# First feature range for eight tiles at once, spread products, paired last transposes, and part of one tile loaded by rows of eight

## What was changed

It does four things. In buffer 1, range 0 (blocks 0 to 29) is multiplied for all eight tiles at once; the products of tiles 0 to 3 on the other 50 blocks are five steps of ten blocks. The last 32 blocks of buffer 0 (`KEPT`) are multiplied in four parts, each after some of buffer 1's pieces are transposed, and the small layers of the first output half work on 32 partitions and 128 columns. In the last range two tiles are transposed by one instruction. For tile 0 of wfts, the last 16 blocks (512 elements, 2 KB of each row) are loaded by 16 loads of eight rows: eight of them bring rows 0 to 63 in place, and eight bring rows 64 to 127 to partitions 0 to 63 of another tile, `moved`; both are transposed on their own, and 16 more products of 32 columns add the moved rows.

```diff
--- before.py
+++ after.py
@@ -26,6 +26,13 @@
 HALF_B = HALF_F // Q
 
 
+LOW, LOW_STEP = 8, 4
+LOW_BLOCKS = 16
+LOW_FIRST = BLOCKS - LOW_BLOCKS
+HALF_P = P // 2
+LOW_STARTS = [q * Q + r for q in range(HALF_P // Q) for r in range(LOW_STEP)]
+
+
 HALF_T = TILES // 2
 HALVES = ((0, 40), (40, 40))
 RANGES = ((0, 30), (30, 20), (50, 15), (65, 10), (75, 5))
@@ -34,16 +41,20 @@
 FIRST_PIECES = 2 * HALF_T - 1
 
 
-SPREAD = ((0, 20), (20, 20), (40, 20), (60, 10), (70, 10))
+
+FIRST_BLOCKS = RANGES[0][1]
+KEPT = ((1, 48, 8), (3, 56, 8), (4, 64, 8), (5, 72, 8))
+SPREAD = ((30, 10), (40, 10), (50, 10), (60, 10), (70, 10))
 STEPS = (*((FIRST_PIECES - 1 + i, first, blocks, 0, HALF_T) for i, (first, blocks) in enumerate(SPREAD)),
-         *((FIRST_PIECES + (i + 1) * HALF_T, first, blocks, HALF_T, HALF_T)
-           for i, (first, blocks) in enumerate(RANGES)))
-
-FIRST_DONE = len(SPREAD) - 1
+         (FIRST_PIECES + HALF_T, 0, FIRST_BLOCKS, 0, TILES),
+         *((FIRST_PIECES + (i + 2) * HALF_T, first, blocks, HALF_T, HALF_T)
+           for i, (first, blocks) in enumerate(RANGES[1:])))
+
+FIRST_DONE = len(SPREAD)
 X1_FIRST, X2_FIRST, Y_FIRST = range(FIRST_DONE + 2, FIRST_DONE + 5)
 
 
-AHEAD_B, AHEAD_T = 24, 6
+AHEAD_B, AHEAD_T = 16, 6
 
 W_SPLIT = 8
 W_BLOCKS = BLOCKS // W_SPLIT
...
@@ -116,12 +128,13 @@
         mixed = [sb(f"mixed{s}", [P, N]) for s in range(SIDES)]
         w_sums = sb("w_sums", [P, N])
         b_sums = sb("b_sums", [P, N // 2])
-        x1_raw = sb("x1_raw", [P, GN])
-        x2_raw = sb("x2_raw", [P, GN])
-        y_raw = sb("y_raw", [PAIRS, GN])
-        x1 = [sb(f"x1_{h}", [P, GN]) for h in range(2)]
-        x2 = [sb(f"x2_{h}", [P, GN]) for h in range(2)]
-        y_out = [sb(f"y_out{h}", [PAIRS, GN]) for h in range(2)]
+
+        x1_raw = sb("x1_raw", [Q, N // 2])
+        x2_raw = sb("x2_raw", [Q, N // 2])
+        y_raw = sb("y_raw", [NQ, N // 2])
+        x1 = [sb("x1_0", [Q, N // 2]), sb("x1_1", [P, GN])]
+        x2 = [sb("x2_0", [Q, N // 2]), sb("x2_1", [P, GN])]
+        y_out = [sb("y_out0", [NQ, N // 2]), sb("y_out1", [PAIRS, GN])]
 
         acc = [ps(f"acc{s}", [P, 512]) for s in range(SIDES)]
         p_cols = ps("p_cols", [P, 512])
...
@@ -199,10 +220,19 @@
         @block.sync
         def _(sp):
             for half in range(2):
-                part = slice(half * HALF_F, (half + 1) * HALF_F)
+                part = slice(half * HALF_F, HALF_F if half == 0 else LOW_FIRST * Q)
                 sp.dma_start(rows[0][:, 0, part], feats[0][:, 0, part]).then_inc(first_loaded[half], 16)
             for t in range(1, TILES):
                 sp.dma_start(rows[t // HALF_T][:, t % HALF_T], feats[0][:, t]).then_inc(row_loaded[t - 1], 16)
+                if t == 2:
+                    for p in LOW_STARTS:
+                        own = slice(p, p + (LOW - 1) * LOW_STEP + 1, LOW_STEP)
+                        sp.dma_start(rows[0][own, 0, low_part], feats[0][own, 0, low_part]).then_inc(low_loaded, 16)
+                if t == 3:
+                    for p in LOW_STARTS:
+                        own = slice(p, p + (LOW - 1) * LOW_STEP + 1, LOW_STEP)
+                        other = slice(HALF_P + p, HALF_P + p + (LOW - 1) * LOW_STEP + 1, LOW_STEP)
+                        sp.dma_start(moved[own], feats[0][other, 0, low_part]).then_inc(moved_loaded, 16)
             sp.wait_ge(unit_done, 1)
             for t in range(TILES):
                 sp.dma_start(raw[0][:, t], feats[1][:, t, 0:HALF_F]).then_inc(loaded[t], 16)
@@ -218,9 +248,11 @@
 
         @block.gpsimd
         def _(pool):
+            nc.gpsimd.memset(rows[0][HALF_P:P, 0, low_part], 0.0).then_inc(upper_zeroed, 1)
             nc.gpsimd.memset(one_row[:], 1.0).then_inc(row_set, 1)
 
             nc.gpsimd.memset(part_row[:], 1.0 / NQ).then_inc(row_set, 1)
+            pool.wait_ge(upper_zeroed, 1)
             nc.gpsimd.memset(w_diag[:], 0.0).then_inc(diag_zeroed, 1)
 
             pool.wait_ge(mix_ready, 2)
@@ -235,7 +267,7 @@
             nc.gpsimd.tensor_scalar(x2[0][:], x2_raw[:], 0.0, 1.0, ALU.max, ALU.min).then_inc(x2_first_ready, 1)
             pool.wait_ge(cols_ready, 1)
             pool.wait_ge(y_first_copied, 1)
-            nc.gpsimd.tensor_scalar(y_out[0][:], y_raw[:], cols[0:PAIRS, C_L2B:C_L2B + 1], None,
+            nc.gpsimd.tensor_scalar(y_out[0][:], y_raw[:], cols[0:NQ, C_L2B:C_L2B + 1], None,
                                     ALU.add).then_inc(y_first_ready, 1)
 
         @block.scalar
@@ -258,13 +290,13 @@
             act.wait_ge(first_summed, 1)
             nc.scalar.copy(b_sums[:], acc[1][:, 0:N // 2]).then_inc(first_copied, 1)
             act.wait_ge(x1_first_sum, 1)
-            nc.scalar.copy(x1_raw[:], p_x1[0][:, 0:GN]).then_inc(x1_first_copied, 1)
+            nc.scalar.copy(x1_raw[:], p_x1[0][0:Q, 0:N // 2]).then_inc(x1_first_copied, 1)
             act.wait_ge(x2_first_sum, 1)
-            nc.scalar.copy(x2_raw[:], p_x2[0][:, 0:GN]).then_inc(x2_first_copied, 1)
+            nc.scalar.copy(x2_raw[:], p_x2[0][0:Q, 0:N // 2]).then_inc(x2_first_copied, 1)
             act.wait_ge(y_first_sum, 1)
-            nc.scalar.copy(y_raw[:], p_y[0][0:PAIRS, 0:GN]).then_inc(y_first_copied, 1)
+            nc.scalar.copy(y_raw[:], p_y[0][0:NQ, 0:N // 2]).then_inc(y_first_copied, 1)
             act.wait_ge(y_first_ready, 1)
-            act.dma_start(halves[0], y_out[0][:]).then_inc(first_stored, 16)
+            act.dma_start(first_out, y_out[0][:].rearrange("q (t r) -> q t r", r=Q)).then_inc(first_stored, 16)
 
         @block.vector
         def _(dve):
@@ -304,8 +336,16 @@
                         dve.wait_ge(first_loaded[half], 16)
                     elif half == 0:
                         dve.wait_ge(row_loaded[t - 1], 16)
-                    part = rows[t // HALF_T][:, t % HALF_T, half * HALF_F:(half + 1) * HALF_F]
+                    end = LOW_FIRST * Q if t == 0 and half == 1 else (half + 1) * HALF_F
+                    part = rows[t // HALF_T][:, t % HALF_T, half * HALF_F:end]
                     nc.vector.transpose(part, part).then_inc(rows_turned, 1)
+                if t == 2:
+                    dve.wait_ge(low_loaded, 16 * len(LOW_STARTS))
+                    part = rows[0][0:HALF_P, 0, low_part]
+                    nc.vector.transpose(part, part).then_inc(low_turned, 1)
+                if t == 3:
+                    dve.wait_ge(moved_loaded, 16 * len(LOW_STARTS))
+                    nc.vector.transpose(moved[:], moved[:]).then_inc(moved_turned, 1)
             for t in range(TILES):
                 dve.wait_ge(loaded[t], 16)
                 if t < TILES - 1:
@@ -313,9 +353,16 @@
                 else:
                     turn(0, 0, HALF_B // 2, t).then_inc(tiles_turned, 1)
                     turn(0, HALF_B // 2, HALF_B // 2, t).then_inc(tiles_turned, 1)
-            for i, piece in enumerate(PIECES):
+            for i, piece in enumerate(PIECES[:-HALF_T]):
                 dve.wait_ge(tail_loaded[i], 16)
                 turn(1, *piece).then_inc(tail_turned, 1)
+
+            for i in range(len(PIECES) - HALF_T, len(PIECES), 2):
+                dve.wait_ge(tail_loaded[i], 16)
+                dve.wait_ge(tail_loaded[i + 1], 16)
+                first, blocks, tile = PIECES[i]
+                part = raw[1][:, tile:tile + 2, first * Q:(first + blocks) * Q]
+                nc.vector.transpose(part, part).then_inc(tail_turned, 2)
 
             dve.wait_ge(b_summed, 1)
             dve.wait_ge(mix_ready, 2)
@@ -350,11 +397,12 @@
                 nc.tensor.matmul(acc[side][:, 0:N], ftb_all[:].rearrange("k a m -> k (a m)"), part_row[:],
                                  start=True, stop=False)
 
-            def add_l1_bias(h):
-                nc.tensor.matmul(p_x2[h][:, 0:GN], l1b_all[:].rearrange("k a m -> k (a m)"), one_row[:, 0:GN],
-                                 start=True, stop=False)
-
-            add_l1_bias(1)
+            def add_l1_bias_first():
+                nc.tensor.matmul(p_x2[0][0:Q, 0:N // 2], l1b_all[:, 0:NQ].rearrange("k a m -> k (a m)"),
+                                 one_row[:, 0:N // 2], start=True, stop=False)
+
+            nc.tensor.matmul(p_x2[1][:, 0:GN], l1b_all[:].rearrange("k a m -> k (a m)"), one_row[:, 0:GN],
+                             start=True, stop=False)
 
             def multiply_rows(group, half):
                 for b in range(half * HALF_B, (half + 1) * HALF_B):
@@ -366,6 +414,14 @@
                         start=False, stop=b >= BLOCKS - NQ, skip_group_check=group > 0)
                 return done
 
+
+            def multiply_moved():
+                weights = w_diag[0:HALF_P].rearrange("p b q s o -> p (b q s o)")
+                for b in range(LOW_FIRST, BLOCKS):
+                    j = b % NQ
+                    nc.tensor.matmul(acc[0][j * Q:(j + 1) * Q, 0:Q], weights[:, b * Q - Q // 2:b * Q + Q // 2],
+                                     moved[:, (b - LOW_FIRST) * Q:(b - LOW_FIRST + 1) * Q], start=False, stop=False)
+
```

(94 more changed lines are left out.)

## The computation

```python
# wfts, bfts: [1024, 5120] f32; ft_w: [4, 5120]; l1_w: [8, 8]; l2_w: [1, 8]
w = einsum('bf,of->bo', wfts, ft_w) + ft_b
b = einsum('bf,of->bo', bfts, ft_w) + ft_b
acc = stm * concatenate([w, b], 1) + (1.0 - stm) * concatenate([b, w], 1)
l1_x = clip(acc, 0, 1)
l2_x = clip(einsum('bi,oi->bo', l1_x, l1_w) + l1_b, 0, 1)
y = einsum('bi,oi->bo', l2_x, l2_w) + l2_b          # [1024, 1]
```

## The kernel as it stood

| | |
|---|---|
| measured time, median | 111.39 us |
| profiled execution: its own time, its span | 111.68 us, 109.9 us |
| VectorE busy | 93.9 us (85%) |
| TensorE matmul busy | 52.0 us (47%) |
| ScalarE, GpSimd busy | 13.8 us, 7.2 us |
| the loads' queue | 6368 packets, 41.95 MB, 92.5% of 16 engines' span |
| DMA rate, 20 to 30 us | 428 GB/s |
| granted TensorE clock, 80 to 90 us | 1.00 |
| granted TensorE clock, 91 to 93 us | 0.50 |
| granted TensorE clock, 97 to 99 us | 1.00 |

### Profiler output for the unedited kernel

How to read it: one execution, slowest core, us unless ns; L and a number is a source line. 1 busy time by engine, 2 the same in 40 slices (tenths; PEclk the granted TensorE clock), 3 DMA queues, 4 the chain that set the end, 5 groups by cost and what they waited for, 6 DMA issues and landing times.

```text
span 109.9 us, 2652 instructions
## 1 busy us (share of the span) xinstructions
PE 52.0 (47%) x1236; PEld 43.7 (40%) x1236; DVE 93.9 (85%) x65; ACT 13.8 (13%) x18; POOL 7.2 (7%) x12
## 2 busy tenths in 40 slices
PE   0087000000069967000029995502989705998771
PEld 0085000000069956000029994401646305988550
DVE  0269949899898957989899999999999999999941
ACT  4269993000000000000000000100000000001000
POOL 8900000000000000000000000020000000001020
PEclk9999999999999999755555599975599985589999
DMA  4999999999999999999999999999999999999500
GB/s 66 382 417 473 417 425 455 388 462 425 417 455 388 461 425 410 453 388 421 425 429 425 412 425 408 425 435 417 412 412 412 412 412 402 396 398 381 192 1 1
DMA packets 6458, 42.20 MB, mean 384 GB/s; under 512 B 784, under 2 KB 2320, under 8 KB 4144
## 3 DMA queue, kind: packets, MB, share of 16 engines
q1 hardware_dynamic: 6368, 41.95, 92.5%
q10 hardware_dynamic: 80, 0.10, 0.4%
HBM read 42.04 MB, written 0.00 MB: 383 GB/s over the span
## 4 chain that ended last, share of the span: by engine, by line
DMA 55%; PE 24%; DVE 12%; SPq 3%; issue 3%; ACT 0%
DMA raw<-wfts 45%; PE acc L372 11%; PE acc L362 11%; DMA raw<-bfts 10%; DVE raw L299 9%; SPq L205 3%; DVE raw L308 3%; SPq L203 1%; PE p_x L398 0%; PE p_l1w L354 0%; PE p_x L405 0%; DVE mixed L322 0%; ACT b_sums L259 0%; PE p_y L412 0%; DVE y_out L330 0%
## 5 line engine op out<-in xcount | busy, mean ns | idle before, releaser
L308 DVE STREAM_TRANSPOSE raw<-raw 128x2560 f32<-128x2560 f32 x16 | 44.6, 2824 | 6.1 <-DMA raw<-wfts 6.1
L299 DVE STREAM_TRANSPOSE raw<-raw 128x2560 f32<-128x2560 f32 (+6 forms) x36 | 45.2, 1325 | 0.2 <-DMA raw<-bfts 0.2
L362 PE MATMUL acc<-raw,w_diag 128*32 128x128 f32 x640 | 23.0, 314 | 37.5 <-DVE raw L308 34.8
L362 PEld LDWEIGHTS acc<-raw,w_diag 128*32 128x32 f32 x640 | 21.7, 129 | 38.7 <-issue 24.2
L372 PE MATMUL acc<-raw,w_diag 128*32 128x128 f32 (+3 forms) x528 | 23.3, 339 | 11.5 <-DVE raw L299 10.3
L372 PEld LDWEIGHTS acc<-raw,w_diag 128*32 128x32 f32 x528 | 17.1, 127 | 17.1 <-DVE raw L299 11.5
L254 ACT COPY w_diag<-w_cols 32x640 f32<-32x640 f32 x8 | 10.4, 1344 | 1.1 <-DVE w_cols L277 1.1
L257 ACT COPY w_sums<-acc 128x256 f32<-128x256 f32 x1 | 0.4, 372 | 53.4 <-PE acc L362 53.4
L228 POOL TENSOR_TENSOR mixed<-w_sums,mix 128x256 f32<-128x256 f32 x1 | 0.7, 728 | 65.7 <-ACT w_sums L257 65.7
L272 DVE COPY to_all<-small 32x128 f32<-32x128 f32 x1 | 0.7, 710 | 4.9 <-DMA small<-params 4.9
L224 POOL MEMSET w_diag<- 128x5120 f32 x1 | 4.4, 4354 | 0.0
(11 more groups left out here) (46 smaller groups left out, 14.6 us busy)
## 6 DMA issues: line engine op xcount, KB each, us to landing
raw<-wfts SPq DMA_DIRECT2D x7, 2560.0 KB, 30.9
raw<-bfts SPq DMA_DIRECT2D x9, 1280.0 KB, 20.8
raw<-bfts SPq DMA_DIRECT2D x6, 640.0 KB, 15.1
raw<-wfts SPq DMA_DIRECT2D x2, 1280.0 KB, 7.5
raw<-bfts SPq DMA_DIRECT2D x4, 480.0 KB, 17.4
raw<-bfts SPq DMA_DIRECT2D x4, 320.0 KB, 15.0
raw<-bfts SPq DMA_DIRECT2D x4, 240.0 KB, 12.2
raw<-bfts SPq DMA_DIRECT2D x4, 160.0 KB, 9.3
```

Source lines behind the costliest of these rows:

```text
L299: return nc.vector.transpose(part, part)
L308: nc.vector.transpose(part, part).then_inc(rows_turned, 1)
L362: done = nc.tensor.matmul(acc[0][j * Q:(j + 1) * Q, group * HALF_T * Q:(group + 1) * HALF_T * Q], w_diag[:, b].rearrange("p q s o -> p (q ...
```

## Expected

DMA engines were taken to bound the kernel up to about 102 us, VectorE close behind, with TensorE lagging at the end. Terms -0.5, -0.26 and -0.3 us were summed to -1.0 us: 110.4 us, range 109.6 to 111.5.

## Measured

The edit cost 1.8% of the run time.

The changed kernel took 113.45 us (median of six, 113.33 to 113.85) against 111.56 us before: ratio 1.0179, 95% interval 1.0156 to 1.0202. The forecast was 110.4 us, 1.0 us faster; the kernel became 1.9 us slower.

A forecast was written before the change was run, and what follows sets the result against it.

The forecast's parts named there:

- 256 KB by loads of eight rows, taken as a gain of 0.3 us from evening out the engines: Tile 0's small loads: on early-ending engines, late ones lose 16 KB each, about 0.6 us; -0.3 us taken.
- About half the engines end a microsecond early, so they have room: DMA shares after about 102 us (0.71, 0.48, 0.07): about half the sixteen engines work roughly a microsecond longer than the others.
- The backlog of TensorE at the end goes, -0.5 us: Merged first range and spread work: after the last transpose only about ten instructions remain, 0.4 us for 0.94, so -0.5 us.
- Paired transposes, -0.26 us: Last range on VectorE: four transposes of 301 ns become two of about 469 ns, 1.20 becomes 0.94 us, -0.26 us.
- VectorE's two extra transposes are absorbed: Two small transposes add 0.7 us to VectorE early, where it waits about 0.5 us for each tile.
- The strongest way to be slower, half clock in the 256-column pass, 112.6 us: Sparse TensorE, half clock near 97.5: pass up to 6.8 instead of 3.4 us, about 112.6 us; slower given 0.13.

## Review

### Why the prediction was wrong

The forecast was 1.0 us faster (110.4 us, range 109.6 to 111.5), and the kernel became 1.9 us slower (113.45 us, ratio 1.0179). There are two main causes, and each is shown by a run that takes it away. The small loads: with tile 0 loaded as before, and the rest of the change kept, the kernel took 112.45 us, so they cost 1.0 us. The form of the first half's small layers: with these back on 128 partitions as well, it took 111.71 us, another 0.6 to 0.7 us (ratios to the kernel before of 1.0085 and 1.0028). What was left, 0.28% (interval 0.10 to 0.45%), is the rest of the change together: merged and spread products and paired transposes brought no gain. In the profile of that last run TensorE ended 0.69 us after the last transpose instead of 0.94, but the pairs took 0.39 us more than the four single transposes before.

- *256 KB by loads of eight rows, taken as a gain of 0.3 us from evening out the engines.* This step failed, in sign too: the loads cost 1.0 us. The sum priced the bytes that the late engines lose and put no price on what the others get. In the changed kernel the first piece of buffer 1 landed at 82.90 instead of 81.93 us, and with the loads alone added to the kernel before it landed at 82.89 and the kernel took 112.5 us. In the load behind the small ones, eight engines were 0.7 to 1.0 us later than before; about 0.6 us of that is their 16 KB more of bytes (an estimate, at 1/16 of 428 GB/s), the rest a cost of the loads. That such loads have a cost beyond their bytes is clearer with eight loads of sixteen rows to their own partitions, which give every engine the bytes it had before: all sixteen engines were 0.8 to 0.9 us late in that load, and the kernel took 113.24 us. So neither moving rows nor using half the engines is needed for the loss. From tile 2 to tile 3, with four such loads between, the ninth completions were 6.88 us apart (21.30 to 28.18) where 6.10 is a tile's time in the kernel before (21.86 to 27.96), 0.19 us for each 32 KB. At the 428 GB/s of the large loads it would be 0.08.

  The trace's packets show that little of this was lost in the 2 KB packets themselves: they took 84 ns (median), for 77 ns by their bytes. The 20 KB packets right behind each group of four small loads took 1.14 and 1.17 us (medians), where such a packet otherwise takes 0.77. The Trainium skill, "DMA: Bandwidth & Descriptors", section "Specifications", gives 512 B as the least transfer for line rate. The packets' own times agree, since these 2 KB packets came near the rate; the loss stands behind them. Small packets are not dear by themselves either: in the kernel before, the last loads bring 80 KB each in rows of 640 B, and their ninth completions were 0.21 to 0.23 us apart, for 0.19 by the bytes. Why the packet behind loads of one row for each engine is held up stays open.
- *About half the engines end a microsecond early, so they have room.* The reading of the DMA shares at the end (0.71, 0.48, 0.07) was right as a picture of the end and wrong as a picture of the time at which the small loads run. At 34 us, all completions of a tile lay within 0.53 us (33.81 to 34.34). The spread came later: by 54 us (tile 7) two engines were 1.4 and 1.8 us behind the median, and in the last load, at 104 us, eight ended 1.2 to 1.6 us after the seventh. The engines fall behind one at a time, each close after a load of code (a 16 KB packet of the profile's instruction queue, on one engine): code loads began at 37.7 and 44.2 us, and the next tiles to complete, at 42 and 48 us, had one and then two late engines. For the changed kernel the queues from 64 to 66 us (packets, MB, share of 16 engines) show one of 3.2% of 16 times 2 us, 1.0 us:

```profile
q1 hardware_dynamic: 90, 0.82, 98.8%
q8 instruction: 1, 0.02, 3.2%
```

The changed kernel's last row tile did land 0.5 us earlier, at 53.66 us. But with eight engines already late, later code loads found late ones: between 63 and 68 us the last completion went from 62.91 to 67.42, 4.5 us for a load that otherwise takes 3.1. Where they fall wasn't chosen by anyone, and with the loads alone the last row tile landed at 55.12 us.
- *The backlog of TensorE at the end goes, -0.5 us.* The products shrank as forecast (60 instructions of 256 columns took 3.65 us for an estimated 3.4), but TensorE's end didn't come nearer to VectorE's: 1.44 us after the last transpose instead of 0.94. The merged range can start only when all eight tiles are there, so the first half was summed at 102.09 instead of 98.85 us (0.97 us of this is the later landing), and its small layers, which stand between the last ranges in TensorE's order, were not ready. The diff also put them on 32 partitions: GpSimd's two clips took 0.63 us each where they had taken 0.32, ScalarE's copies 0.26 for 0.19. The forecast left this part of the diff out of its sum. With the loads undone, the old form and the merged range together, the first half was summed at 101.2 us and TensorE no longer waited for its layers, so the form on 32 partitions is what turned the late sum into a loss. There TensorE ended 0.69 us after the last transpose, a gain of 0.25 and not 0.5 us: the last ten instructions took 0.64 us for an estimated 0.4. Whether the new form costs anything where the sum is early is not shown.
- *Paired transposes, -0.26 us.* This term was wrong in sign. Each of the two took 0.49 us for an estimated 0.47, but the four single ones had not cost four times 0.301 us: they overlap, and from the end of the transpose before them to their own end 0.90 us passed (104.20 to 105.11). With the pairs it was 1.16 us in the changed kernel (105.10 to 106.26), with an idle stretch of 0.25 us in front of them for which the trace names no releaser, and 1.29 us in the run of 111.71 us (104.29 to 105.58), with 0.39 us idle between the two. In the changed kernel this was off the path, since TensorE was waiting for GpSimd. It was on the path in the run of 111.71 us, and what the gap is stays open; pairs weren't run alone.
- *VectorE's two extra transposes are absorbed.* Right: 0.66 us each, and the last row tile's transposes began at 53.69 us, right at its landing.
- *The strongest way to be slower, half clock in the 256-column pass, 112.6 us.* It didn't happen: the granted clock was 1.00 from 88 to 108 us, and the pass took 3.65 us and not 6.8. From 90 to 96 us that is better than in the kernel before, which had 0.50 there. That the kernel became slower at all, as this rival had it, came about in another way.

### What to carry to other kernels

A load counts by its last engine. Before evening out the engines' ends, look at how their completions lie at the time when the extra work will run, and price each small load from a measured one, not from its bytes.

Where an in-order engine has side work between the steps of the main path, the side chain's length on the other engines is part of the main path as soon as its start moves later. Keep its operands wide in partitions and short in columns, or put it where the main path waits anyway.

### What the runs showed of the hardware

- A load of one 2 KB row for each of sixteen engines, queued between 2.6 MB loads, took 0.15 to 0.19 us (ninth completions 28.18 to 34.87 and 21.30 to 28.18 us, less 6.10, by four), about twice its bytes' share of 0.08. The 2 KB packets took 84 ns each; the loss stood in the first 20 KB packet behind them, 1.14 to 1.17 us (medians) for 0.77.
- Code loads of 16 KB go through the same DMA engines; each took about 1 us of one engine, and the completions of the loads show such delays staying with an engine for the rest of the kernel. The profile lists nine packets on the instruction queue, 0.15 MB, before and after alike.
- TensorE stood for 0.92 us inside its last step in the kernel before with the small loads added, and for 1.64 us in the run with the loads undone and the first range as two products again; the trace names no releaser for either. In the eight profiles of this case there are 24 such waits of over 0.5 us after the first 30 us, and every one ended 2.3 to 2.6 us after a 16 KB load on the instruction queue began (for these two, at 104.89 and 100.81 us). The kernel before has three, the last from 102.10 to 102.86 us. That makes late code the likely cause, but it wasn't tried, and not every code load was followed by a wait. In the second case the granted clock then fell to 0.50 and the kernel took 113.6 us.
- GpSimd's clip of 4,096 values took 0.32 us as 128x32 and 0.63 us as 32x128.
